# Two-layer attention and expert kernel: tokens in the rows of the accumulating bank, late output links, and two experts moved into the tail of layer 1's attention

## Chip, cores and metric

One NeuronCore of a Trainium2 chip runs the whole kernel. The metric is device time in microseconds of one launch; lower is better.

## The reference, cut to what matters

The input is `x` of 8 batches x 512 tokens x 128 features. Every batch goes through two layers by itself. Each layer adds an attention and a feed-forward network of 8 experts, both computed from the same normalised `x`:

```python
x = L0_attn_x                                   # (8, 512, 128)
xn = _layernorm(x)
x = x + _L0_attn_ref(xn, ...) + _L0_ffn_ref(xn, ...)
xn = _layernorm(x)
x = x + _L1_attn_ref(xn, ...) + _L1_ffn_ref(xn, ...)
```

Layer 0's attention has 16 heads of width 64 in windows of 64 tokens, plus 16 learned keys and values per head; its input is normalised once more (`hn`). Layer 0's experts are all computed and mixed by routing weights: `sum_e w[t,e] * (silu(x Wg[e]) * (x Wu[e])) Wd[e]`, where the weights come from a sigmoid, a band test and a top-2 fallback over 8 values per token. Layer 1's attention has 16 heads of width 8 with rotary position and a causal mask over all 512 tokens. Layer 1's network picks one expert per token by argmax: `gelu(x W1[e] + b1[e]) W2[e] + b2[e]`.

## The kernel before, in words

The program is written out by hand for each engine: one stream for TensorE (`block.tensor`), ScalarE, GpSimd (POOL), VectorE (DVE) and SyncE (SP, which issues all DMAs). Nothing is scheduled by a planner; the order on each engine is the order of the code, and each engine waits for named semaphores. `PER` (line 68) holds how often each semaphore is raised per batch.

TensorE writes into 7 PSUM banks that go round, and an eighth, `ysum` (line 264), that accumulates. `claims()` (line 117) lists every use of the seven banks in TensorE's order together with the semaphore that frees it; `bank_plan()` (line 227) hands out the bank that was used longest ago. A `claim` in the TensorE stream waits until the former user of that bank is done. Six banks go round while a bank is held for layer 1's weighted values.

For a batch `b` the order on TensorE is as follows.

- **Layer 0**, in two halves `a` of 8 heads (line 661). Scores against the learned keys (lines 667 and 668), four tiles of scores (lines 676 and 680) that ScalarE exponentiates (line 904) and POOL masks (line 1032), then two experts (`expert0`, line 606: one broadcast of the routing weights `wb`, three products for `gate`, three for `up`), the denominators (lines 691 and 696), and so on, with the queries of the second half, the rough scores that give the maxima (`rough0`, line 531), the weighted values (line 657) and the other experts between. For an expert, ScalarE makes a tanh (`tanh0`, line 881) and DVE three elementwise products (`glu_fn`, lines 1293, 1296 and 1300).
- Twenty-six products per batch go into `ysum`: eight of `down0` (line 621), eight of `out0` (line 631), eight of `down1` (line 626), the bias `b2` (line 745) and the output projection of layer 1 (line 840). The weight matrix is the stationary operand and 512 tokens stream past it, so that `ysum` has features in its rows and tokens in its columns. It is therefore copied to `yT` by ScalarE (lines 922 and 968) and turned back by four transposes (`turn`, line 505, called in lines 719 and 843) into a bank, from which DVE adds it to the residual (lines 1344 and 1437).
- **Layer 1**. A loop of 69 slots (line 808, `SLOTS`). Slot `s` issues rough scores job `s` (lines 769 to 775; 44 jobs, so slots 0 to 43), scores job `s - 19` (line 787) and, three slots later, the weighted values of a finished tile (line 803). ScalarE's exponentials (line 958) go into a ring of 8 buffers, POOL masks them (line 1050). DVE takes the maxima of the rough jobs (line 1398).
- In the same slots lies the next batch's routing. Slot 44 turns `xn` (`TURN_X`), slot 46 multiplies by the router (`TURN_Z`, line 567), DVE's routing steps start in slot 47 (`route_zone`) and go on in slots 51 to 59 (`split_x`, then `ROUTE_AT` = 52 and on). These are 37 short steps of DVE, each waiting for the one before.

After the last slot TensorE turns layer 0's maxima for the next batch, makes two tiles of values, turns the attention's output (`ocT`), makes two more tiles, multiplies by `wo1` (line 840), turns the routing weights (`wT`) and turns `y1`. SP then stores the output, and loads the maxima rows (`rows0`) and the inputs of the next batch.

Of the kernel before, what the change touches and what calls it, by code (L numbers as in the profile page):

```python
# [16 lines left out]
P = 128  # L17
BATCH = 8
# [32 lines left out]
def sized_jobs(widths, order):  # L51
# [22 lines left out]
    "pm_scores": 2, "pm_probs": 2, "pt_zeroed": 2, "scores_made": 8, "probs_made": 16, "probs_masked": 16,  # L74
# [3 lines left out]
    "y0_copied": 1, "y0_turned": 1, "x1_ready": 1,  # L78
# [6 lines left out]
    "out1_added": 1, "hidden_made": 8, "gelu_made": 8, "down1_added": 8, "y1_copied": 1, "y1_turned": 1,  # L85
# [11 lines left out]
TURN_X, TURN_Z = 44, 46  # L97
ROUTE_AT = 52
# [5 lines left out]
LAST_DOWN = 14  # L104

# [11 lines left out]
def claims():  # L117
# [40 lines left out]
    add(0, "wT", "wT_copied", 1)  # L158
    for b in range(BATCH):
        more = b + 1 < BATCH  # L160
        for a in range(2):
            add(b, ("pm_scores", a), "pm_probs", a + 1)
            for t in range(NT):
# [3 lines left out]
            expert(b, 4 * a)  # L167
            expert(b, 4 * a + 1)
            add(b, ("den", a), "rden_made", a + 1)
            if a == 0:  # L170
                q_jobs(b, 1, range(HH))
            expert(b, 4 * a + 2)
            spread_jobs(b, a)
            if a == 0:
                rough_jobs(b, 1)
            pv_jobs(b, a)
# [7 lines left out]
        add(b, "y0", "x1_ready", 1)  # L184
# [13 lines left out]
        for slot in range(SLOTS):  # L198
# [6 lines left out]
            if slot in EXPERT_AT:  # L205
                add(b, ("hidden", EXPERT_AT[slot]), "gelu_made", EXPERT_AT[slot] + 1)
            if slot == TURN_X and more:
                add(b + 1, "xT", "xT_copied", 1)
            if slot == TURN_Z and more:
                add(b + 1, "z", "route0", 1)  # L210
            for g in range(NG):
# [4 lines left out]
        if more:  # L216
            add(b + 1, ("maxT", 0), "maxT_copied", 1)
            v_jobs(b + 1, 0, range(2))
        add(b, "ocT", "ocT_copied", 1)
        if more:  # L220
            v_jobs(b + 1, 0, range(2, NT))
            add(b + 1, "wT", "wT_copied", 1)
        add(b, "y1", "out_ready", 1)
# [21 lines left out]
START = {"stored": 1, "y1_turned": 1, "y1_copied": 1}  # L245
# [3 lines left out]
def build(nc, ins, out):  # L249
    plan = PLAN  # L250
    with ExitStack() as ctx:
# [56 lines left out]
        QS8 = QS[:, 0:2, :, :].rearrange("p a h t -> p (a h) t")  # L308
# [48 lines left out]
        yT = act[:, 0, :]  # L357
# [41 lines left out]
        def _(sp):  # L399
# [17 lines left out]
            def rows0(up, a):  # L417

                sp.wait_ge(sem["maxT_copied"], up("maxT_copied", a + 1))
                sp.dma_start(mrows0[a].rearrange("j h t -> (j h) t"), mT).then_inc(sem["max_stored"], 16)  # L420
                sp.wait_ge(sem["max_stored"], up("max_stored", 16 * (a + 1)))
                sp.dma_start(QS8[MROW:MROW + 2, :, :], mrows0[a]).then_inc(sem["max_rows"], 16)


# [1099 lines left out]
```

## Time and profile before

| what | value |
|---|---|
| three timed runs | 1342.46, 1336.09, 1341.89 us; median 1341.89 |
| the profiled execution's own time | 1339.7 us |
| its span, first to last instruction | 1338.0 us |
| TensorE busy | 87% of the span (its weight loads 52%) |
| VectorE, ScalarE, GpSimd busy | 63%, 42%, 23% |
| mean granted TensorE clock | 0.974 |
| chain that ended last | PE 56%, DVE 25%, DMA 7%, ACT 5%, issue 3%, POOL 2% |

The 1.7 us between the span and the time lie around the instructions. Batches repeat: the addition at line 1344 starts at 145.94 us in batch 0, 303.07 in batch 1, 460.30 in batch 2 and 617.32 in batch 3, so a batch takes about 157 us. Starts below are microseconds from the start of the span. A float32 matmul stands in the records as two instructions. A matmul's end is modelled; how long TensorE is held is better read from the start of one instruction to that of the next.

### The profile page before, as it was taken

To read this page: it belongs to the slowest core of one execution; us is meant where nothing else is said; L and a number is where in the kernel's file an instruction comes from. 1 tells how busy PE (TensorE), PEld (TensorE's weight loads), DVE (VectorE), ACT (ScalarE), POOL (GpSimd) and SP (SyncE) were. 2 spreads that over 40 slices of the span, in tenths; PEclk is the share of its full clock that TensorE was granted. 3 is DMA by queue.
4 is the path that set the end of the run, shared out by engine and by line. 5 is a ranking of instruction groups with operands and counts; after the bars stand their busy time and mean duration, and the time that the engine had idled before them with its cause. 6 is when DMAs were issued, how large, how long until landed. Compare 5 with 4: busy or idle time off the path is not lost.

```text
span 1338.0 us, 24287 instructions
## 1 busy us (share of the span) xinstructions
PE 1165.2 (87%) x9488; PEld 698.8 (52%) x9488; DVE 846.5 (63%) x1895; ACT 556.9 (42%) x1001; POOL 303.3 (23%) x599
## 2 busy tenths in 40 slices
PE   2589988999889998899889998899988998889877
PEld 2456544656445654556446554465644565455543
DVE  7854686647854587545865478564775459754563
ACT  0243336333554336533364334633355432653135
POOL 6121014220250104310142202412034110421013
PEclk9889999999999999999999999999999999999898
DMA  6000120003000030000300012000300003000030
GB/s 240 17 1 3 41 56 16 13 1 83 15 26 2 1 84 14 26 2 24 73 3 25 2 61 37 26 3 1 83 15 26 2 1 84 14 18 2 28 69 10
DMA packets 34625, 41.82 MB, mean 31 GB/s; under 512 B 3560, under 2 KB 29296, under 8 KB 34480
## 3 DMA queue, kind: packets, MB, share of 16 engines
q1 hardware_dynamic: 34512, 40.27, 11.3%
q8 instruction: 76, 1.25, 0.4%
q14 instruction: 37, 0.30, 0.1%
HBM read 25.06 MB, written 15.20 MB: 30 GB/s over the span
## 4 chain that ended last, share of the span: by engine, by line
PE 56%; DVE 25%; DMA 7%; ACT 5%; issue 3%; POOL 2%; SPq 1%; POOLq 0%; DVEq 0%; ACTq 0%
DMA KS<-scratch 5%; PE banks L501 5%; PE banks L502 5%; PE banks L503 5%; PE banks L657 4%; PE banks L621 4%; DVE mx L1398 4%; PE banks L510 4%; PE banks L775 3%; PE banks L631 3%; PE banks L803 3%; PE banks L787 3%; PE banks L680 3%; PE banks L696 2%; POOL big L1032 2%
## 5 line engine op out<-in xcount | busy, mean ns | idle before, releaser
L1398 DVE TENSOR_REDUCE mx<-banks 128x1 f32<-128x384 f32 (+3 forms) x352 | 204.1, 631 | 46.5 <-PE banks L775 44.7
L958 ACT ACTIVATE big<-banks 128x512 f32<-128x512 f32 (+1 forms) x352 | 176.9, 560 | 121.6 <-PE banks L787 119.0
L1050 POOL TENSOR_SCALAR_AFFINE_SELECT big<-big 128x128 f32<-128x128 f32 (+2 forms) x352 | 123.0, 350 | 447.1 <-ACT big L958 437.2
L851 ACT ACTIVATE big<-banks 128x512 f32<-128x512 f32 x192 | 113.9, 599 | 126.8 <-PE banks L503 113.2
L1032 POOL TENSOR_SCALAR_AFFINE_SELECT big<-big 64x512 f32<-64x512 f32 x128 | 83.9, 655 | 344.3 <-ACT big L904 329.5
L775 PE MATMUL banks<-KS,QS 96*128 96x384 bf16 (+3 forms) x512 | 117.4, 300 | 0.0
L787 PE MATMUL banks<-QS,KS 98*128 98x256 bf16 (+3 forms) x512 | 113.1, 300 | 3.8 <-DMA QS<-mrows 3.8
L1293 DVE SCALAR_TENSOR_TENSOR glu<-act,banks 128x512 f32<-128x512 f32 x64 | 43.9, 686 | 108.8 <-ACT act L888 107.2
L803 PE MATMUL banks<-big 128*32 128x512 f32 (+3 forms) x1024 | 95.5, 445 | 13.4 <-POOL big L1050 13.1
L939 ACT ACTIVATE act<-banks,small 128x512 f32<-128x512 f32 x64 | 44.0, 688 | 142.2 <-PE banks L503 142.2
L1308 DVE TENSOR_TENSOR oT<-banks,spread 128x512 f32<-128x512 f32 x64 | 44.3, 692 | 91.9 <-PE banks L631 62.7
L888 ACT ACTIVATE act<-banks 128x512 f32<-128x512 f32 x64 | 38.3, 599 | 147.3 <-PE banks L503 147.1
L904 ACT ACTIVATE big<-banks 64x512 f32<-64x512 f32 x128 | 75.9, 593 | 14.0 <-PE banks L680 11.2
L621 PE MATMUL banks<-glc,wd 128*128 128x512 f32 x128 | 70.3, 631 | 6.5 <-DVE glc L1300 6.5
L772 PE MATMUL banks<-mask,identb 128*128 128x128 bf16 x384 | 74.4, 221 | 0.0
L501 PE MATMUL banks<-hTs,aq 128*128 128x512 f32 x128 | 56.0, 438 | 15.2 <-DVE gpm L1264 15.2
L626 PE MATMUL banks<-act,w 128*128 128x512 f32 x128 | 66.8, 603 | 0.0
L680 PE MATMUL banks<-big,hT 128*64 128x512 f32 x256 | 65.9, 594 | 0.0
L787 PEld LDWEIGHTS banks<-QS,KS 98*128 98x128 bf16 x512 | 44.9, 99 | 39.5 <-issue 13.4
L1122 DVE CAST big<-big 128x512 f16<-128x512 f32 x128 | 50.2, 425 | 21.1 <-ACT big L851 20.9
L631 PE MATMUL banks<-oT,wo 128*128 128x512 f32 x128 | 61.8, 605 | 0.4
L657 PEld LDWEIGHTS banks<-big 128*64 128x64 f32 x1024 | 55.6, 137 | 12.1 <-issue 12.1
(237 smaller groups left out, 2287.8 us busy)
## 6 DMA issues: line engine op xcount, KB each, us to landing
scratch<-big SPq DMA_DIRECT2D x16, 384.0 KB, 2.6
QS<-scratch SPq DMA_DIRECT2D x32, 192.0 KB, 3.8
KS<-scratch SPq DMA_DIRECT2D x32, 192.0 KB, 5.1
scratch<-big SPq DMA_DIRECT2D x16, 256.0 KB, 2.2
xin<-in_x SPq DMA_DIRECT2D x8, 256.0 KB, 3.5
x<-in_x SPq DMA_DIRECT2D x8, 256.0 KB, 3.2
scratch<-big SPq DMA_DIRECT2D x16, 128.0 KB, 1.8
out<-hn SPq DMA_DIRECT2D x8, 256.0 KB, 2.5
```

The costliest lines, as they stand in the source:

```text
L501: pe.matmul(o, w[0], m[0], start=first, stop=False, skip_group_check=True)
L621: pe.matmul(ysum, wd[:, e, :], glc[:, e % 2, :], start=(e == 0), stop=(e == NE - 1), skip_group_check=True).then_inc(sem["down0_added"], 1)
L657: mm = pe.matmul(o[DH0 * r:DH0 * (r + 1), P * t:P * (t + 1)], v[:, t, DH0 * h:DH0 * (h + 1)], PT[:, t, h, :], start=False, stop=True, skip ...
L680: mm = pe.matmul(o[SEG * w:SEG * (w + 1), :].rearrange("p (h q) -> p h q", h=HH), hT[:, k:k + SEG], q32[:, :, k:k + SEG], start=False, sto ...
L775: mm = pe.matmul(o[:, w * j:w * (j + 1)], QS[0:MROW, g % LOADED, h0 + j, P * t:P * (t + 1)], KS[0:MROW, g % LOADED, h0 + j, 0:w], start=Fa ...
L787: mm = pe.matmul(o[:, w * j:w * (j + 1)], KS[0:MROW + 2, g % LOADED, h0 + j, P * i:P * (i + 1)], QS[0:MROW + 2, g % LOADED, h0 + j, P * i: ...
L803: mm = pe.matmul(o[32 * h:32 * h + 32, P * i:S], v1[:, i, GH * g + h, :], ring[:, (NEJ * g + n) % RING, w * (h - h0):w * (h - h0 + 1)], st ...
L851: scalar.activation(dst, src, ACT.Copy).then_inc(sem[done], 1)
L958: scalar.activation(ring[:, m % RING, 0:w * k], bank(b, ("scores1", m))[:, 0:w * k], ACT.Exp)\
L1032: pool.affine_select(out=block_, in_=block_, compare_op=ALU.is_ge, fill=0.0, base=0, pattern=[[0, HH], [1, SEG]], channel_multiplier=-1).t ...
L1050: pool.affine_select(out=block_, in_=block_, compare_op=ALU.is_ge, fill=0.0, base=0, pattern=[[0, k], [1, P]], channel_multiplier=-1).then ...
L1398: dve.reduce_max(mx1[:, 0, t, h0:h0 + k], bank(b, ("rough1", slot))[:, 0:w * k].rearrange("p (h k) -> p h k", h=k), AX)\
```

## The change

- **Form of the accumulating products.** A new `add_product` computes each of the 26 products as four: 128 tokens are the stationary operand and the 128x128 weight matrix streams past. `ysum` then has tokens in its rows. The two ScalarE copies to `yT`, the two sets of four transposes, and the banks `y0` and `y1` go away; DVE adds `ysum` itself.
- **Output links late.** The turn of layer 1's attention output, its copy and its product with `wo1` are issued in the next batch: the turn behind the scores of the learned keys, the product behind the four score tiles. The store of the output follows from there.
- **Experts 0 and 1 of the next batch early.** Their TensorE work lies in slots 55 and 60, tanh and DVE's products in slots 57 and 62. For that the next batch's turn of `xn`, its router product and its routing steps move to slots 33, 34 and 43 to 51, and the turn of the routing weights to slot 53. Layer 0's first half then has four queries where the two experts were, and expert 2 behind the rough scores.
- **Maxima rows.** They are turned in slot 15, stored during the loop, and loaded when the third head group is done (into buffers 1 and 2 of `QS` in place of 0 and 1). POOL clears `PT` in two parts.

```diff
-TURN_X, TURN_Z = 44, 46
-ROUTE_AT = 52
+TURN_X, TURN_Z = 33, 34
+TURN_MAX = 15
+ROUTE_AT = 44
+TURN_W = 53
+FIRST_AT = {55: 0, 60: 1}
+TANH_AT = {57: 0, 62: 1}
...
+            def add_product(tokens, w, first, last):
+
+                for t in range(NT):
+                    mm = pe.matmul(ysum[:, P * t:P * (t + 1)], tokens[:, P * t:P * (t + 1)], w, start=(first and t == 0), stop=last,
+                                   skip_group_check=True)
+                return mm
...
-                    pe.matmul(ysum, wd[:, e, :], glc[:, e % 2, :], start=(e == 0), stop=(e == NE - 1),
-                              skip_group_check=True).then_inc(sem["down0_added"], 1)
+                    if e == 0 and b:
+                        pe.wait_ge(sem["out_ready"], up("out_ready", 0))
+                    add_product(glc[:, e % 2, :], wd[:, e, :], e == 0, e == NE - 1).then_inc(sem["down0_added"], 1)
...
+                    if a == 0 and b:
+                        turn_out1(up_last, claim_last)
...
-                    expert0(4 * a)
-                    expert0(4 * a + 1)
+                    if a == 0 and b:
+                        add_out1(up_last)
+                    if a == 0:
+                        queries(up, claim, 1, range(CH))
+                    else:
+                        expert0(up, claim, 4)
+                        expert0(up, claim, 5)
...
-                    down0(4 * a)
                     if a == 0:
-                        queries(up, claim, 1, range(HH))
-                    expert0(4 * a + 2)
-                    spreads0(a)
-                    if a == 0:
+                        queries(up, claim, 1, range(CH, HH))
+                        down0(0)
+                        spreads0(0)
                         rough0(up, claim, 1)
+                        expert0(up, claim, 2)
...
-                turn(claim("y0"), lambda t: yT[:, P * t:P * (t + 1)],
-                     lambda t: pe.wait_ge(sem["y0_copied"], up("y0_copied", 1)) if t == 0 else None).then_inc(sem["y0_turned"], 1)
...
+                    if slot == TURN_MAX and more:
+                        turn_maxima0(up_next, claim_next, 0)
                     if slot == TURN_X and more:
                         turn_x(up_next, claim_next)
                     if slot == TURN_Z and more:
                         route_product(up_next, claim_next)
+                    if slot == TURN_W and more:
+                        turn_weights(up_next, claim_next)
+                    if slot in FIRST_AT and more:
+                        expert0(up_next, claim_next, FIRST_AT[slot])
...
                 if more:
-                    turn_maxima0(up_next, claim_next, 0)
-                    values0(up_next, claim_next, 0, range(2))
-                turn(claim("ocT"), lambda t: o1v[:, t, :, :].rearrange("p h d -> p (h d)"),
-                     lambda t: pe.wait_ge(sem["o1_ready"], up("o1_ready", NG)) if t == 0 else None).then_inc(sem["ocT_made"], 1)
-                if more:
-                    values0(up_next, claim_next, 0, range(2, NT))
-                pe.wait_ge(sem["ocT_copied"], up("ocT_copied", 1))
-                pe.matmul(ysum, wo1, ocT, start=False, stop=True, skip_group_check=True).then_inc(sem["out1_added"], 1)
-                if more:
-                    turn_weights(up_next, claim_next)
-                turn(claim("y1"), lambda t: yT[:, P * t:P * (t + 1)],
-                     lambda t: pe.wait_ge(sem["y1_copied"], up("y1_copied", 1)) if t == 0 else None).then_inc(sem["y1_turned"], 1)
+                    values0(up_next, claim_next, 0, range(NT))
+                else:
+                    turn_out1(up, claim)
+                    add_out1(up)
...
+                    if slot in TANH_AT and more:
+                        tanh0(b + 1, TANH_AT[slot])
...
-                copy(up, yT, ysum, "down0_added", NE, "y0_copied")
...
+                    if more and slot == TURN_MAX + 1:
+                        turned_maxima0(b + 1, 0)
+                    if more and slot == TURN_W:
+                        copy_weights(b + 1)
+                    if more and slot in TANH_AT:
+                        glu_fn(b + 1, TANH_AT[slot])
...
-                dve.wait_ge(sem["y0_turned"], up("y0_turned", 1))
+                dve.wait_ge(sem["down0_added"], up("down0_added", NE))
                 dve.wait_ge(sem["residual_loaded"], up("residual_loaded", 16))
-                dve.tensor_tensor(x1[:, :, :], x[:, :, :], bank(b, "y0").rearrange("p (t d) -> p t d", t=NT), ALU.add)\
+                dve.tensor_tensor(x1[:, :, :], x[:, :, :], ysum.rearrange("p (t d) -> p t d", t=NT), ALU.add)\
```

What the numbers of slots do to the streams is shown at three places. First TensorE before the change, at the end of the loop of slots: the last weighted values (L803, output `banks` from `big`, the ring), the turn of those values (from `oT`), the turn of layer 0's maxima (from `mpx`), and the first values of the next batch (`wv`, `hTs`).

```order
L803 MATMUL banks<-big 32x384 [waits probs1_masked]
L803 MATMUL banks<-big 32x384 x3
L803 MATMUL banks<-big 32x256 [waits probs1_masked]
L803 MATMUL banks<-big 32x256 x3
L803 MATMUL banks<-big 32x128 [waits probs1_masked]
L803 MATMUL banks<-big 32x128 x3
L510 MATMUL banks<-small,oT 128x128 [waits pv1_copied,probs1_made]
L510 MATMUL banks<-small,oT 128x128 x3
L510 MATMUL banks<-identb,mpx 128x128 [waits max0,pv1_copied]
L510 MATMUL banks<-identb,mpx 128x128 x3
```

Now TensorE after the change, from slot 53: the turn of the routing weights (from `wpx`), scores jobs 35 and 36 (L833 is the old line 787), weighted values (L849, the old 803), and expert 0 (L617 is the old 609).

```order
L535 MATMUL banks<-identb,wpx 128x128 [waits route0,probs1_made]
L535 MATMUL banks<-identb,wpx 128x128 x3
L833 MATMUL banks<-QS,KS 128x512 [waits probs1_made]
L849 MATMUL banks<-big 32x128 [waits probs1_masked]
L849 MATMUL banks<-big 32x128 x3
L833 MATMUL banks<-QS,KS 128x512 [waits probs1_made]
L617 MATMUL banks<-wT,selw 128x512 [waits wT_copied,probs1_made]
L526 MATMUL banks<-xTs,wg 128x512 [waits x_splits,probs1_made]
```

The turn now stands ahead of nine scores jobs (35 to 43), and waits for all 37 routing steps (`route0`). A few rows on, behind expert 0, stand the scores jobs 37 to 41 and expert 1:

```order
L833 MATMUL banks<-QS,KS 128x384 [waits wT_copied]
L833 MATMUL banks<-QS,KS 128x384 [waits probs1_made] x2
L849 MATMUL banks<-big 32x512 [waits probs1_masked]
L849 MATMUL banks<-big 32x512 x3
L833 MATMUL banks<-QS,KS 128x384 [waits glu_c]
L833 MATMUL banks<-QS,KS 128x256 [waits glu_a]
L833 MATMUL banks<-QS,KS 128x256
L617 MATMUL banks<-wT,selw 128x512 [waits wT_copied,glu_b]
```

Scores job 40 gets the bank that held expert 0's `wb`, and so waits for the last of DVE's three products (`glu_c`). Third, DVE after the change, from the end of slot 43 (the first rows are the split of `xT` and the copy of the turned maxima; the L1457 rows ahead of them are the old line 1398):

```order
L1134 CAST xTs<-xT 128x512 [waits xT_copied,max1_parts]
L1136 TENSOR_TENSOR xTs<-xT,xTs 128x512 [waits x_splits]
L1470 COPY glc<-banks 8x512 [waits max1_stored1,maxT1_made]
L1217 TENSOR_SCALAR rt<-rt 128x32 [waits route_tanh]
L1218 SCALAR_TENSOR_TENSOR rt<-rt 128x32 [waits route0]
L1445 RECIPROCAL rdn<-banks 128x32 [waits o1_turned,route0]
L1449 TENSOR_TENSOR spread<-banks,rdn 128x4x32 [waits o1_ready]
L1449 TENSOR_TENSOR spread<-banks,rdn 128x4x32
L1223 TENSOR_TENSOR rt<-rt 128x32 [waits route_exp]
```

All routing steps from here on stand behind the last reduction of the rough scores, as before; the split and the first two steps moved ahead of the normalisation (L1445).

## Rows read from the trace of the kernel before

**Rows 1.** Timeline, TensorE, batch 2's tail (start us, duration us, line, instruction, [idle <-releaser]).
```profile
522.61 0.95 PE L567 MATMUL banks<-small,xT 128*128 128x8 f32 x8
...
526.74 0.60 PE L787 MATMUL banks<-QS,KS 98*128 98x512 bf16 x2
...
533.65 1.09 PE L803 MATMUL banks<-big 128*32 128x256 f32 x16 [0.29 <-POOL big L1050]
...
535.55 0.63 PE L510 MATMUL banks<-small,oT 128*128 128x128 f32 x4 [0.81 <-ACT oT L851]
...
540.26 0.63 PE L510 MATMUL banks<-small,spread 128*128 128x128 f32 x4 [2.40 <-DVE spread L1390]
...
545.56 0.41 PE L676 MATMUL banks<-QS,neg 98*64 98x512 bf16 x2
```

**Rows 2.** Timeline, DVE, the same stretch: last reduction, copy, normalisation, routing steps.
```profile
520.15 0.69 DVE L1398 TENSOR_REDUCE mx<-banks 128x1 f32<-128x512 f32 x1 [0.37 <-PE banks L775]
...
522.54 0.41 DVE L1411 COPY glc<-banks 8x512 bf16<-8x512 bf16 x1 [0.98 <-PE banks L510]
...
522.88 0.34 DVE L1386 RECIPROCAL rdn<-banks 128x32 f32<-128x32 f32 x1
...
524.38 0.54 DVE L1086 CAST xTs<-xT 128x512 fp32r<-128x512 f32 x1
...
528.46 0.19 DVE L1175 TENSOR_TENSOR rt<-rt 128x32 f32<-128x32 f32 x1 [0.48 <-ACT rt L869]
...
535.20 1.47 DVE L1211 TENSOR_SCALAR rt<-rt 128x32 f32<-128x32 f32 x1
```

**Rows 3.** Timeline, exponentials of the tail; experts 0 and 1; DVE's products.
```profile
528.26 2.69 ACT L958 ACTIVATE big<-banks 128x512 f32<-128x512 f32 x6
...
549.99 0.39 PE L609 MATMUL banks<-wT,selw 128*128 128x512 bf16 x1
...
551.61 0.39 PE L609 MATMUL banks<-wT,selw 128*128 128x512 bf16 x1
...
552.51 0.69 DVE L1293 SCALAR_TENSOR_TENSOR glu<-act,banks 128x512 f32<-128x512 f32 x1 [1.29 <-ACT act L888]
...
554.02 0.69 DVE L1300 TENSOR_TENSOR glc<-glu,banks 128x512 f32<-128x512 f32 x1
```

**Rows 4.** The page's costliest groups: ScalarE's tanh.
```profile
L888 ACT ACTIVATE act<-banks 128x512 f32<-128x512 f32 x64 | 38.3, 599 | 147.3 <-PE banks L503 147.1
```

**Rows 5.** Timeline, TensorE, layer 0's first half: denominators, rough scores, turned maxima.
```profile
553.85 1.96 PE L696 MATMUL banks<-big,esel 128*32 128x128 f32 x64
...
566.34 0.40 PE L536 MATMUL banks<-gpm,hT 128*128 128x128 f16 x4 [1.12 <-DVE glc L1300]
...
574.44 0.40 PE L510 MATMUL banks<-identb,mpx 128*128 128x128 bf16 x4
```

**Rows 6.** Timeline, end of layer 0 in batch 3: last product, turn, addition.
```profile
614.75 1.12 PE L621 MATMUL banks<-glc,wd 128*128 128x512 f32 x2 [0.78 <-DVE glc L1300]
...
616.65 0.63 PE L510 MATMUL banks<-small,act 128*128 128x128 f32 x4 [0.78 <-ACT act L851]
...
617.32 0.69 DVE L1344 TENSOR_TENSOR x<-x,banks 128x512 f32<-128x512 f32 x1 [2.62 <-PE banks L510]
```

**Rows 7.** Busy time in stretches, of L626 alone, then of L734 alone; PEclk last but two.
```profile
481.27:482.13 0.86, 0.86 (x2) 0.19 (x1) 1.00 0.97 349
...
1100.56:1101.45 0.89, 0.86 (x7) 0.89 (x8) 1.00 0.00 0
```

**Rows 8.** Stretches, all engines, granted clock (third from the end); then TensorE's timeline at batch 3's boundary.
```profile
698.70:702.40 3.70, 3.70 (x11) 2.83 (x12) 0.30 (x1) 1.59 (x3) 0.00 (x0) 0.56 0.03 9
...
1275.20:1278.90 3.70, 0.25 (x2) 0.16 (x3) 0.00 (x0) 0.00 (x0) 0.00 (x0) 1.00 1.05 193
1279.30:1282.70 3.40, 3.40 (x14) 2.33 (x12) 1.89 (x3) 0.66 (x1) 0.00 (x0) 0.51 0.75 110
...
705.58 0.41 PE L676 MATMUL banks<-QS,neg 98*64 98x512 bf16 x2
```

More of the change, by code:

```diff
@@ L104 @@
 LAST_DOWN = 14
+LAST_HIGH = 1 + max(EXP_JOBS[m % NEJ][0] for m in range(NEJ * (NG - 1), NEJ * NG) if m % RING >= RING // 2)
 def maxima_slot(g):
@@ L158, in claims @@
     add(0, "wT", "wT_copied", 1)
+    expert(0, 0)
+    expert(0, 1)
     for b in range(BATCH):
@@ L210, in claims @@
                 add(b + 1, "z", "route0", 1)
+            if slot == TURN_W and more:
+                add(b + 1, "wT", "wT_copied", 1)
+            if slot in FIRST_AT and more:
+                expert(b + 1, FIRST_AT[slot])
             for g in range(NG):
@@ L464, in _ @@
                     rows_group(g)
+                    if g == 0 and more:
+                        store_rows0(upto(b + 1), 0)
                     if g + 2 >= LOADED and g + 2 < NG:
@@ L818, in _ @@
                         down1(NE - 1)
+                    if slot == TURN_MAX and more:
+                        turn_maxima0(up_next, claim_next, 0)
                     if slot == TURN_X and more:
@@ L822, in _ @@
                         route_product(up_next, claim_next)
+                    if slot == TURN_W and more:
+                        turn_weights(up_next, claim_next)
+                    if slot in FIRST_AT and more:
+                        expert0(up_next, claim_next, FIRST_AT[slot])
                     for g in range(NG):
@@ L898, in _ @@
                     scalar.activation(ppm[:, :], bank(b, ("pm_scores", a)), ACT.Exp).then_inc(sem["pm_probs"], 1)
-                    scalar.wait_ge(sem["pt_zeroed"], up("pt_zeroed", 2))
+                    if a == 0 and b:
+                        copy(upto(b - 1), ocT, bank(b - 1, "ocT"), "ocT_made", 1, "ocT_copied")
+                    scalar.wait_ge(sem["pt_zeroed"], up("pt_zeroed", 4))
                     for t in range(NT):
@@ L963, in _ @@
                 if more:
-                    values0(b + 1, 0, range(2))
-                copy(up, ocT, bank(b, "ocT"), "ocT_made", 1, "ocT_copied")
-                if more:
-                    values0(b + 1, 0, range(2, NT))
-                copy(up, yT, ysum, "out1_added", 1, "y1_copied")
+                    values0(b + 1, 0, range(NT))
+                else:
+                    copy(up, ocT, bank(b, "ocT"), "ocT_made", 1, "ocT_copied")
         @block.gpsimd
@@ L1432, in _ @@
                         route_parts(up_next)
[L1433 to L1438 removed]
+                if not more:
+                    add_output(up)
 SETUP_KEYS = 1
```

209 lines of the change are left out of this document (116 added, 93 removed).

## The prediction, made before the changed kernel was run

> **What bounds the kernel now.** I read the page first: TensorE is busy 87% of the span, DVE 63%, and the chain that ended last is TensorE's for 56% and DVE's for 25%. So time is won only where TensorE stands still or its work shrinks. Then I went through batch 2's timeline for the places where TensorE waits; the other batches repeat it. The largest is the boundary of two batches [rows 1]: the last weighted values are issued at 533.65, and layer 0's scores start only at 545.56. Inside, TensorE waits 2.40 us for DVE at 540.26, with the attention's output behind DVE's routing steps. In layer 0's first half there is one wait of 1.12 us [rows 5], and at its end two of 0.78 us around the copy and turn of `y0` [rows 6]. The tail of the slot loop (TensorE has no rough scores after slot 43) looks idle enough for two experts. Whether it is depends on when their routing weights exist, and that is DVE's matter [rows 2].
>
> **The form of the products.** One 128x512 float32 product holds TensorE for 0.86 us. Four products of the new shape (128x128 stationary, 128 columns past it) already exist at line 734: eight weight loads and their matmuls took 0.89 us at full clock [rows 7]. So each of the 26 products per batch costs 0.03 to 0.04 us more, 1.0 us per batch; the ends are nothing (where a product hides beside a wait) and 1.3 us. The Trainium skill ("TensorE: Matmul & The Clock Gate", LDWEIGHTS) has a load's time set by its 128 columns, about 107 ns. By that estimate eight loads take 0.86 us and the new form would cost nothing; the row decides for 1.0.
>
> **The turn of `y0`.** After the last product at 614.75 (0.86 us) come a wait of 0.78, four transposes at 616.65 and, at 617.32, the addition [rows 6]. Now DVE can add from about 615.85, and TensorE's next queries start at 615.6 instead of 617.0. The normalisation behind the addition feeds TensorE soon after, so I take 1.4 us per batch as won, in all eight. The last batch wins about the same once more at its end, where `y1`'s copy and turn go (1.5 us).
>
> **The tail, in batch 2's time.** Turn of `xn` and router product move from slots 44 and 46 into slots 33 and 34, where TensorE is busy: 0.4 us for four transposes, 0.8 for the router product [rows 1], something for the copy between. I take 1.3 us of delay for the last rough job (ends 0.3, if waits there absorb it, and 1.8). Its reduction, at 520.15 before [rows 2], starts at 521.45. From there DVE works without a break:
> - reduction and three steps for the maxima 1.4 us, to 522.85; split of `xT` 1.26 (0.54 + 0.69 and gaps), copy of the turned maxima 0.41, two routing steps 0.45: to 524.95. ScalarE's route exponentials stand before its exponential 26 and wait for these two steps, but catch up later.
> - normalisation 0.8 us (begun at 522.88 before), to 525.75.
> - thirty-two routing steps. Twenty-seven of them lie between 528.46 and 535.20: 0.25 us each, so 8.0 us, to about 533.7. The first of the last five, a tensor_scalar at 535.20, took 1.47 us beside POOL's clearing of `PT`; that overlap is gone, as the clearing is now later than the routing. The Trainium skill ("SBUF — State Buffer") describes a port that such a DVE instruction and a POOL instruction hold one at a time, and the trace agrees.
>
> TensorE's slot 53 was reached at about 527 (scores jobs 33 and 34 start at 526.74 [rows 1]) and should now be reached near 529. There stands the turn of the weights, which needs all 37 steps. **TensorE waits from about 529 to 533.7, and nine scores jobs stand behind it**, so ScalarE, POOL and the values run dry too. Then:
> - turn and scores jobs 35, 36 with values: 535.0. Expert 0 takes 1.62 us on TensorE (distance of two experts, [rows 3]): 536.6. Jobs 37 to 39 and values: 537.9.
> - Job 40 needs expert 0's `wb` bank. ScalarE makes exponentials 37 and 38 (0.45 us each, six in 2.69 [rows 3]) and the tanh (0.60 [rows 4]): 538.4. DVE's three products take 2.2 us (552.51 to 554.71 [rows 3]): 540.65. **A second wait of 2.7 us.**
> - Job 41, expert 1 (1.62), jobs 42 and 43, values, the last exponentials and masks: values done at 545.1, copied 545.8, turned 546.3. Four tiles of values 2.8 us ((1.62 - 0.21)/2 = 0.70 for a triple of products), scores of the learned keys 1.1, turn of the output 0.4: layer 0's scores start at 550.65 instead of 545.56, 5.1 us later.
>
> **What it gives back.** From there to the turn of layer 0's second maxima were 28.9 us (545.56 to 574.44). Two experts are gone (3.24) and so is the wait of 1.12; expert 2 now stands behind the rough scores. The late output product comes in (0.86). POOL's masks hold the denominators as before (main part at 553.85, 8.3 us after the scores began [rows 5]); the four queries and the late product fill that time as the experts did. Balance 5.1 - 3.5 = 1.6 us later. The turn of the maxima in slot 15 and its copy on DVE, busy there with reductions, cost some 0.3 us; storing and loading the maxima rows during the loop is off the path. SP's queue has the next input load ahead of the output store; both are early. In place of the store DVE's addition waits, but nothing needs it before the first `down0`.
>
> **The clock.** At 1275.20 to 1278.90 TensorE did next to nothing for 3.7 us, and the stretch from 1279.30 was granted 0.51, which is 1.2 GHz. At batch 3's boundary, after the wait of 2.4 us, 698.70 to 702.40 was granted 0.56 [rows 8]; the scores came 6.9 us after the turn at 698.70, where batch 2 had 5.3 (540.26 to 545.56): 1.6 us. The two new waits, 4.7 and 2.7 us, lie among sparse work, so I expect one such fall in each of seven tails, 1.6 us each. Ends: none, and two per tail (3.2 us). The Trainium skill ("TensorE: Matmul & The Clock Gate", the HAM clock gate) says that idleness of TensorE brings the slow rate back; the rows above agree.
>
> **Sum.** Per boundary 1.6 + 0.3 - 1.4 + 1.0 = 1.5 us, seven times 10.5. Last batch: 1.0 - 1.4 - 1.5 = -1.9. Batch 0's first half loses its wait, -1.1. Clock: 7 x 1.6 less about two falls that boundaries had before (batch 3's and, I assume, one more) = 8. Total 15.5 us on the profiled execution's 1339.7: **1355 us**. That time is 2.2 below the median of the runs shown, 1341.89, so against the median it is 1.0% slower. Own range of this case: clock ends, form and delay of the rough job give 1341 to 1374.
>
> **Rivals.** (A) *The tail hides the experts.* Decides if the weights exist when TensorE reaches slot 53, near 529: DVE would have to be 4.7 us earlier. For it: before, TensorE stood still for a good part of slots 53 to 65 (526.74 to 535.55 for some 4 us of work). Against it: thirty-six dependent steps behind the last reduction. If the waits are half as long as summed and the clock doesn't fall: 1.5 - 3.7 = -2.2 per boundary, 7 x -2.2 - 3.0 = -18, so 1321. With no wait at all, scores would start 3.8 us before 545.56, and 3.5 come back as above: -7.4 per boundary, about 1285. (B) *It cancels.* The early turns cost 0.3 instead of 1.3 and the clock doesn't fall beyond what it did: 7 x 0.5 - 3.0 = +0.5, 1340. (C) *Two falls of the clock per tail*: 11 us more than my sum, 1366. The two waits are 3 us apart, so nothing in the rows excludes it.
>
> **Chances.** A measurement of this kernel tells about 0.5% from no change. My case and C together 0.55 (C 0.12 of it), B 0.20, A 0.25. Faster by over 0.5%: 0.25. Within: 0.20. Slower by over 0.5%: 0.55. Range for 8 in 10: down into A to 1316, since one in ten is left below; up to C with some more, 1372.
>
> **What would show it.** In the changed profile: TensorE idle at the turn of `wpx` behind DVE for 3 us or more in each of seven tails; scores job 40 idle behind DVE's `glc` product for 2 to 3 us; half clock inside the tails; scores of the next batch 16 to 18 us after the turn of `wpx`; no wait at `y0`'s place, with the addition 1.2 us behind the last product; 0.89 us for four products; no wait at the rough scores of the first half. It is wrong if the turn of `wpx` waits under 1 us, or if the bound of the tail is ScalarE with TensorE's wait inside it.

## The result and the profile after

The changed kernel takes 1363.69 us (median of four runs, 1362.84 to 1370.93) against 1341.39 for the kernel before (four runs): ratio 1.0187, 95% interval 1.015 to 1.0224. It is slower, by 1.5 to 2.2% by the interval (the two medians alone are 1.7% apart; a fifth run, outside the median, took 1365.62). The profiled execution is the longest of the four, 1370.93 us, 31.2 above the profiled one of before. The page of the changed kernel:

```profile
span 1369.2 us, 26556 instructions
...
PE 1183.6 (86%) x10578; PEld 825.5 (60%) x10672; DVE 818.1 (60%) x1895; ACT 545.7 (40%) x985; POOL 308.1 (23%) x615
...
PEclk7699999999989999999989999899998999989899
```

TensorE is busy 18 us longer than before and in a smaller share of the span; in the third line the tenths of its clock drop to 8 once in most batches. Its waits, over all batches (total, times, longest):

```profile
PE banks L535 <- DVE wpx L1263: 35.9, 8, 5.1
...
PE banks L821 <- DMA KS<-scratch: 15.8, 11, 2.1
...
PE banks L833 <- DVE glc L1284: 15.0, 7, 2.4
```

The first and the last are new: the turn of the routing weights (line 535) waits for DVE's last routing step in each of the seven tails (the eighth time is batch 0's), and a scores job waits for expert 0's third product. Both are in TensorE's timeline of batch 2's tail, which answers to [rows 1]:

```profile
539.46 0.64 PE L849 MATMUL banks<-big 128*32 128x256 f32 x8
544.50 0.58 PE L535 MATMUL banks<-identb,wpx 128*128 128x128 bf16 x4 [4.40 <-DVE wpx L1263]
...
546.50 0.99 PE L526 MATMUL banks<-xTs,wg 128*128 128x512 f32 x1
...
552.62 0.56 PE L833 MATMUL banks<-QS,KS 98*128 98x384 bf16 x3 [2.37 <-DVE glc L1284]
...
558.14 0.63 PE L535 MATMUL banks<-small,oT 128*128 128x128 f32 x4 [0.81 <-ACT oT L895]
...
563.02 0.41 PE L716 MATMUL banks<-QS,neg 98*64 98x512 bf16 x2
```

DVE's timeline shows why, as [rows 2] did for the kernel before: from the start of the last reduction it works without a break until the end of the last of 37 steps, 11.75 us later. The tensor_scalar step that took 1.47 us beside POOL's clearing takes 0.18 us here (543.28), so the prediction was right to drop that overlap.

```profile
532.60 0.69 DVE L1457 TENSOR_REDUCE mx<-banks 128x1 f32<-128x512 f32 x1 [0.37 <-PE banks L821]
...
537.10 0.25 DVE L1225 TENSOR_SCALAR rw<-rw 128x4 f32<-128x4 f32 x1
...
543.28 0.18 DVE L1259 TENSOR_SCALAR rt<-rt 128x32 f32<-128x32 f32 x1
...
544.16 0.19 DVE L1263 TENSOR_TENSOR wpx<-rt,wpx 128x32 bf16<-128x32 f32 x1
...
551.87 0.69 DVE L1284 TENSOR_TENSOR glc<-glu,banks 128x512 f32<-128x512 f32 x1
```

The clock, in stretches of all engines (granted clock third from the end): first TensorE's wait in batch 2 and what follows it, then a stretch between the two waits of batch 3.

```profile
541.00:544.50 3.50, 0.00 (x1) 0.03 (x1) 2.84 (x16) 0.00 (x0) 0.00 (x0) 0.95 0.00 0
544.50:547.70 3.20, 3.20 (x17) 1.80 (x19) 0.41 (x1) 1.19 (x2) 0.59 (x2) 0.52 0.02 5
...
707.50:711.00 3.50, 3.50 (x9) 1.94 (x8) 0.00 (x0) 0.76 (x3) 0.29 (x1) 0.50 0.00 0
```

0.50 is 1.2 GHz: the expert after the idle time is computed at half the rate. Added up over one-microsecond stretches, TensorE stood at that rate for 61 us in the seven tails (3.4 us in batch 2, 6.8 in batch 0, 10.2 in the others), against 6.8 us before. And there is a fall that I hadn't looked for, in slot 22 of the loop, in six batches (20 us in all); here batch 2's:

```profile
512.35 0.38 PE L535 MATMUL banks<-identb,mpx 128*128 128x128 bf16 x4 [1.59 <-DVE mpx L1465]
```

And the stretch behind it:

```profile
513.70:517.00 3.30, 3.30 (x15) 0.79 (x14) 1.23 (x3) 1.04 (x3) 0.88 (x3) 0.53 0.02 5
```

By stages, as means of the seven batches that have a successor (us; each from the first instruction of the kind to the next):

| stretch | before | after |
|---|---|---|
| x1 addition to the last reduction of the slot loop | 60.3 | 63.6 |
| last reduction to layer 0's scores | 25.9 | 32.3 |
| scores to the turn of the second maxima | 28.9 | 25.1 |
| that turn to the next x1 addition | 42.6 | 41.6 |
| batch | 157.7 | 162.5 |

7 x 4.85 = 34.0, less 0.6 ahead of the first addition and 2.2 behind the last: 31.2.

### The profile page after: what moved, and what is told of

Read it like the earlier page. It is cut to its first block, busy times and chain, and to the rows that moved or that the text cites. A ratio compares the mean times of both kernels' runs of the same rounds, so it can differ in the third digit from the quotient of the medians.

```text
span 1369.2 us, 26556 instructions
## 1 busy us (share of the span) xinstructions
PE 1183.6 (86%) x10578; PEld 825.5 (60%) x10672; DVE 818.1 (60%) x1895; ACT 545.7 (40%) x985; POOL 308.1 (23%) x615
## 3 DMA queue, kind: packets, MB, share of 16 engines
q8 instruction: 85, 1.39, 0.4%
## 4 chain that ended last, share of the span: by engine, by line
PE 63%; DVE 24%; DMA 6%; issue 4%; ACT 2%; POOL 1%; SPq 1%; DVEq 0%; POOLq 0%; ACTq 0%
PE banks L542 10%; PE banks L526 7%; PE banks L527 6%; PE banks L528 6%; DVE mx L1457 5%; PE banks L695 4%; PE banks L720 4%; PE banks L821 4%; DMA KS<-scratch 4%; PE banks L833 4%; PE banks L849 3%; PE banks L535 3%; PE banks L741 2%; DMA scratch<-big 2%; PE banks L818 1%
## 5 line engine op out<-in xcount | busy, mean ns | idle before, releaser
L1457 DVE TENSOR_REDUCE mx<-banks 128x1 f32<-128x384 f32 (+3 forms) x352 | 206.9, 634 | 59.2 <-PE banks L821 57.6
L833 PE MATMUL banks<-QS,KS 98*128 98x256 bf16 (+3 forms) x512 | 125.5, 322 | 16.8 <-DVE glc L1284 15.0
L821 PE MATMUL banks<-KS,QS 96*128 96x384 bf16 (+3 forms) x512 | 121.3, 306 | 20.6 <-DMA KS<-scratch 15.8
L849 PE MATMUL banks<-big 128*32 128x512 f32 (+3 forms) x1024 | 101.2, 469 | 7.0 <-POOL big L1099 5.5
L833 PEld LDWEIGHTS banks<-QS,KS 98*128 98x128 bf16 x512 | 46.3, 103 | 60.2 <-DVE glc L1284 21.5
L542 PE MATMUL banks<-wd,glc 128*128 128x128 f32 x512 | 70.6, 281 | 6.4 <-DVE glc L1284 6.4
L542 PEld LDWEIGHTS banks<-wd,glc 128*128 128x128 f32 x512 | 64.5, 191 | 17.9 <-DVE glc L1284 12.4
L542 PEld LDWEIGHTS banks<-w,act 128*128 128x128 f32 x512 | 66.7, 192 | 6.8 <-ACT act L987 2.3
L542 PE MATMUL banks<-w,act 128*128 128x128 f32 x512 | 68.6, 277 | 0.0
L542 PE MATMUL banks<-wo,oT 128*128 128x128 f32 x512 | 63.9, 278 | 0.0
```

Source lines behind the costliest of these rows:

```text
L542: mm = pe.matmul(ysum[:, P * t:P * (t + 1)], tokens[:, P * t:P * (t + 1)], w, start=(first and t == 0), stop=last, skip_group_check=True)
L821: mm = pe.matmul(o[:, w * j:w * (j + 1)], QS[0:MROW, g % LOADED, h0 + j, P * t:P * (t + 1)], KS[0:MROW, g % LOADED, h0 + j, 0:w], start=Fa ...
L833: mm = pe.matmul(o[:, w * j:w * (j + 1)], KS[0:MROW + 2, g % LOADED, h0 + j, P * i:P * (i + 1)], QS[0:MROW + 2, g % LOADED, h0 + j, P * i: ...
L849: mm = pe.matmul(o[32 * h:32 * h + 32, P * i:S], v1[:, i, GH * g + h, :], ring[:, (NEJ * g + n) % RING, w * (h - h0):w * (h - h0 + 1)], st ...
L1457: dve.reduce_max(mx1[:, 0, t, h0:h0 + k], bank(b, ("rough1", slot))[:, 0:w * k].rearrange("p (h k) -> p h k", h=k), AX)\
```

## Experiments

The experiments ran on three chips. Each ratio is to the kernel before on the same chip, where its median was 1341.6, 1340.7 and 1340.6 us; where two experiments are compared by their medians, the chips may differ. Each kernel does the whole computation. The diffs show the lines that say what moved.

**Late** moves the turn and the experts to where their inputs are.

```diff
-TURN_W = 53
-FIRST_AT = {55: 0, 60: 1}
-TANH_AT = {57: 0, 62: 1}
+TURN_W = 60
+FIRST_AT = {63: 0, 65: 1}
+TANH_AT = {64: 0, 67: 1}
```

> The changed kernel with three constants altered: the turn of the routing weights moves from slot 53 to 60, the experts from slots 55 and 60 to 63 and 65 (no scores job is issued behind them), their tanh and products to 64 and 67. Theory 1 (the tail pays for DVE's chain of 37 routing steps, for which TensorE waits 4.4 us with nine scores jobs behind it, and for expert 0's wb bank, 2.4 us): seven slots of scores jobs now run beside that chain, the wait at the turn of wpx falls under 2 us, job 40 waits for nothing, layer 0's scores start 3 to 6 us earlier than in the changed kernel: 7 x 4 = 28 us, so 1336 (1322 to 1345). Theory 2 (what costs is not the place of the two waits but the extra work in the slots: the early turns, the new form of products): within 5 us of 1363.

1307.1 us, ratio 0.9745 (0.9725 to 0.9764): 56.6 us faster than the changed kernel, twice what I expected, and faster than before. Theory 2 falls. TensorE's timeline of batch 2 (the last reduction lay at 513.97, so the turn comes 12.0 us behind it, as late as in the changed kernel):

```profile
524.52 0.56 PE L833 MATMUL banks<-QS,KS 98*128 98x384 bf16 x3
526.01 0.38 PE L535 MATMUL banks<-identb,wpx 128*128 128x128 bf16 x4 [0.93 <-ACT big L1006]
...
527.59 0.58 PE L526 MATMUL banks<-xTs,wg 128*128 128x512 f32 x1
...
535.35 0.50 PE L526 MATMUL banks<-wv,hTs 128*128 128x512 f32 x1 [0.98 <-DVE glc L1284]
...
537.77 0.41 PE L716 MATMUL banks<-QS,neg 98*64 98x512 bf16 x2
```

The turn stands at the same distance, but seven slots of scores and values are done before it; its own wait is 0.93 us and not for DVE, and the scores follow 11.8 us behind it, not 18.5. No tail had half clock, which the expectation had left out of its 4 us per boundary: from the last reduction to the scores late takes 23.8 us in the mean, the changed kernel 32.3.

**Noexp** takes the two experts back into layer 0's first half.

```diff
-TURN_W = 53
-FIRST_AT = {55: 0, 60: 1}
+TURN_W = 99
+FIRST_AT = {}
@@ claims, and the same on each engine
-                q_jobs(b, 1, range(CH))
+                expert(b, 0)
+                expert(b, 1)
```

> The changed kernel with only the two early experts undone: experts 0 and 1 and the turn of the routing weights are back behind the slot loop and in layer 0's first half; tokens in rows, early turns of the maxima, of xn and of the routing product and the late output links stay. Theory 1: the waits of 4.4 and 2.4 us go and 3.24 us of experts come back per boundary; scores start 7 us earlier than in the changed kernel, 3.5 are lost behind them, clock falls in the tail go too (1.6 to 3 us each boundary): 7 x (3.5 + 2) = 38 less 5 for the early turns left in place, 1330 to 1342, near or under the kernel before. Theory 2: above 1352, since the early turns and the form are still there.

1304.6 us, ratio 0.9728 (0.9699 to 0.9756). The early experts cost 59 us in the changed kernel; placed late they cost 2.5: the scores come 4.0 us later than in noexp, and 3.2 are given back. The 2.5 us are within the spread of noexp's own four runs (1301.6 to 1307.7), so even well placed the two experts gain nothing that can be measured. But I expected 1330 to 1342, so the rest of the change brings some 37 us, not few. The next runs take that apart.

**Form** is the kernel before with the new form of its 26 products, and without the turns of `y0` and `y1`.

```diff
-                    pe.matmul(ysum, w2[:, e, :], act[:, e % 2, :], start=False, stop=False, skip_group_check=True)\
-                        .then_inc(sem["down1_added"], 1)
+                    add_product(act[:, e % 2, :], w2[:, e, :], False, False).then_inc(sem["down1_added"], 1)
```

> The kernel before with the form of products alone: 26 products per batch as four of 128x128 with the tokens in rows, no copy and turn of y0 and y1. By my sum: 8 x (1.0 - 1.4) - 1.5 = -4.7 us against the kernel before, so 1337 (1331 to 1342); the addition of x1 comes 1.2 us behind the last product. If the weight loads don't hide (1.3 us more per batch instead of 1.0, or a fall of the clock beside them): 1342 or more. If they hide wholly: 8 x -1.4 - 1.5 = -12.7, 1329.

1323.1 us, ratio 0.9864 (0.9847 to 0.9882): 18 us won where I expected 4.7. Four of the new products hold TensorE 0.89 us, one of the old ones 0.86, as in the sum. The largest thing that I had left out is the turn of `y1` in each of the seven boundaries. In batch 2 layer 0's scores now start 1.39 us behind the turn of `wpx`:

```profile
541.15 0.63 PE L507 MATMUL banks<-small,spread 128*128 128x128 f32 x4 [2.41 <-DVE spread L1381]
...
543.91 0.39 PE L507 MATMUL banks<-identb,wpx 128*128 128x128 bf16 x4
...
545.30 0.41 PE L676 MATMUL banks<-QS,neg 98*64 98x512 bf16 x2
```

Before it was 2.57 us: 1.2 us per boundary, 8.3 in all. Some 5 us are left. The rest of a batch is 1.2 us shorter in the mean where the sum had 0.4, about 5.5 us in seven: from the scores to the turn of the second maxima it takes 28.9 us with either form, so the 1.0 us per batch that I had put on the products hardly shows. The added loads hide beneath the matmuls nearly whole. The Trainium skill ("TensorE: Matmul & The Clock Gate", LDWEIGHTS) puts a load at about 107 ns, by which estimate the eight would be free; measured are 0.03 us for a product taken by itself.

**Links** adds to form the late output link (`ocT` turned and added behind the next batch's scores). It isn't quite alone, as the expectation has it: expert 2 stands behind the rough scores, the maxima's rows are loaded when the third head group is done, and POOL clears `PT` in two parts, as in the changed kernel.

```diff
-TURN_X, TURN_Z = 33, 34
-TURN_MAX = 15
-ROUTE_AT = 44
+TURN_X, TURN_Z = 44, 46
+TURN_MAX = 99
+ROUTE_AT = 52
@@ noexp, and the first maxima are turned, stored and loaded behind the slot loop
```

> As oldroute, and the turn, storing and loading of layer 0's first maxima back behind the slot loop: beside the form, only the late output link is left of the change. The form alone took 1323.1. Theory 1 (the output link's turn, copy and product behind the first scores save the wait for the attention's output, about 1.5 to 2 us per boundary): 1323 - 7 x 1.7 = 1311 (1307 to 1318), but the maxima's DMA of some 4 us may stand open, since no output work is left to cover it: then 1318 to 1330. Rival (the early maxima are what saves, by freeing DVE and SP at the boundary): 1320 to 1326.

1306.4 us, ratio 0.9751 (0.9712 to 0.9791): 16.7 us less than form, 2.4 per boundary. That this equals the wait of 2.41 us in the rows above is chance. That wait is gone, and so is the one of 1.1 us at the rough scores, and no boundary has half clock (form had it in four of seven, at 1.45 us each). Against this TensorE now waits for the maxima's rows (waits of the whole run), 1.7 us per boundary:

```profile
PE banks L714 <- DMA QS<-mrows: 12.2, 7, 2.4
```

**Oldroute** has that cover back: the turn of the maxima in slot 15, the routing as before.

```diff
-TURN_X, TURN_Z = 33, 34
-ROUTE_AT = 44
+TURN_X, TURN_Z = 44, 46
+ROUTE_AT = 52
@@ against noexp
```

> The kernel of noexp with the turn of xn and the routing product back in slots 44 and 46 and the routing steps from slot 52 on. It prices the early routing without the experts. Theory 1 (the early turns take 1.3 us from the slots but DVE's chain ends 9 slots earlier, so that the attention's output doesn't queue behind it): the wait of some 2.4 us at the boundary comes back and 1.3 us in the slots go: 1304.6 + 7 x (1 to 2) = 1312 to 1319. Rival (the late output link already hides that wait, so the early turns are a cost alone): 1304.6 - 7 x 1.3 = 1295.

1295.6 us, ratio 0.9656 (0.9635 to 0.9678). 10.8 us less than links, 1.55 per boundary. It is a balance: from the last reduction to the scores the profiles are 2.7 us apart (the DMA wait of 1.7 us and the turn with its copy are gone), and the last reduction comes 1.3 us later. And the rival holds, not theory 1: without experts that need them, the early turns cost 9.0 us and bring nothing.

**Turnsonly** moves the two turns, not DVE's steps.

```diff
-TURN_X, TURN_Z = 44, 46
+TURN_X, TURN_Z = 33, 34
@@ against oldroute
```

> The kernel of oldroute with only the turn of xn and the routing product in slots 33 and 34, the routing steps still from slot 52 on. noexp, with both early, is 9.0 us slower than oldroute. My prediction put 1.3 us per batch on the turns themselves: 1295.6 + 9 = 1304.6 (1302 to 1307). Rival (DVE's routing steps between the last reductions and the maxima, from slot 44 on, are what costs): 1294 to 1298.

1303.7 us, ratio 0.9714 (0.969 to 0.9737): 8.1 of the 9 us are the turns in TensorE's busy slots, 1.2 per batch. That is the net price. In batches 0, 1 and 3, which have no half clock in the loop in either profile, the last reduction comes 1.9 us later than in oldroute, where the prediction had 1.3, and the stretch behind it is 0.4 us shorter in the mean. DVE's early steps cost some 0.9 in all, less than these medians can tell apart.

**W53late** leaves the turn in slot 53 and moves only the experts.

```diff
-FIRST_AT = {55: 0, 60: 1}
-TANH_AT = {57: 0, 62: 1}
+FIRST_AT = {63: 0, 65: 1}
+TANH_AT = {64: 0, 67: 1}
```

> The changed kernel with only the experts moved, from slots 55 and 60 to 63 and 65; the turn of the weights stays in slot 53 with its wait of 4.4 us for DVE. The version with the turn in slot 60 took 1307.1, the changed kernel 1363.7. Theory 1 (the first wait costs most, since nine scores jobs and the exponentials stand behind it, and it brings the half clock): it waits 4.4 us as before, 7 x 4.4 = 31 us and half-clock stretches of 3.4 us per tail, 1338 to 1352; the second wait (bank of wb) is gone. Rival (the second wait and the experts among the scores jobs cost most): 1310 to 1325.

1348.8 us, ratio 1.0059 (1.0041 to 1.0077). Theory 1 holds. Against late only one turn of four transposes stands seven slots earlier, and it costs 41.7 us; the second wait, with the experts among the scores jobs, makes the other 14.9 (the ten runs of w53late spread over 8 us, so these two prices are good to a few us).

**W53fill and warm** ask what of it is the clock: four products fill the wait, in w53late and in the changed kernel. Their sums are overwritten by the turn.

```diff
+                o = claim("wT")
+                for _ in range(fill):
+                    pe.matmul(o, wd[:, 0, :], cos[:, :], start=True, stop=True)
@@ the turn goes into o; in the slot loop
-                        turn_weights(up_next, claim_next)
+                        turn_weights(up_next, claim_next, fill=4)
```

> The kernel of w53late (turn of the weights in slot 53, experts at 63 and 65; 1348.8 us) with four 128x512 float32 products ahead of the turn, 3.4 us that fill its wait of 4.5 us; late (turn in slot 60) takes 1307.1. It parts those 41.7 us into the wait with the jobs behind it and the clock. If the clock makes half of it (6.8 us at half clock in five of seven tails, 1.7 to 3.4 us each): 1329 to 1338. If the wait and the jobs behind it make nearly all: 1343 to 1350. If the clock makes nearly all: 1307 to 1315.

> The changed kernel with four 128x512 float32 products ahead of the turn of the routing weights in each of the seven tails, into the bank that the turn then overwrites: 3.4 us of TensorE's wait of 4.4 us are filled. It measures the clock by itself. If the idle wait makes the clock fall: the half-clock stretches behind the turn (544.5 to 547.7 in batch 2, two in other tails) go or shrink, 1.6 to 3 us per tail, 1343 to 1352. If the sparse work behind it, or the second wait, makes it fall: the same half-clock stretches, within 3 us of 1363; if the fill comes at half clock itself it delays the turn by up to 2 us, 1363 to 1377.

W53fill takes 1335.6 us (0.9956, 0.994 to 0.9972), 13.2 less than w53late by doing more work. Warm takes 1351.8 (1.0083, 1.0061 to 1.0106), 11.9 less than the changed kernel. TensorE's timeline of batch 2 in w53late, and the stretch behind its turn:

```profile
537.42 0.58 PE L535 MATMUL banks<-identb,wpx 128*128 128x128 bf16 x4 [4.38 <-DVE wpx L1263]
...
543.53 0.85 PE L849 MATMUL banks<-big 128*32 128x384 f32 x8 [0.28 <-POOL big L1099]
```

```profile
537.50:540.90 3.40, 3.31 (x21) 1.17 (x24) 0.41 (x1) 1.91 (x5) 0.85 (x3) 0.50 0.02 5
```

The same two views of w53fill:

```profile
530.55 3.70 PE L605 MATMUL banks<-cos,wd 128*128 128x512 f32 x8
534.93 0.40 PE L535 MATMUL banks<-identb,wpx 128*128 128x128 bf16 x4 [0.68 <-DVE wpx L1266]
...
539.54 0.85 PE L852 MATMUL banks<-big 128*32 128x384 f32 x8 [0.28 <-POOL big L1102]
```

```profile
534.40:538.00 3.60, 2.51 (x25) 0.91 (x25) 0.82 (x4) 2.34 (x5) 1.17 (x4) 1.00 0.00 0
```

The same jobs take 4.6 us behind the filled wait and 6.1 behind the empty one. Half clock in the seven tails: 41 us in w53late, none in w53fill, 10 in warm. So of the 41.7 us about 13 are the clock and 28 the wait itself with the jobs behind it. The Trainium skill ("TensorE: Matmul & The Clock Gate", Loop structure matters more than you think) says that a long wait between matmuls sends TensorE to the lower rate; the traces agree, with this price.

**Tmax28** asks whether the turn of the maxima in slot 15 belongs to the fall of the clock in slot 22.

```diff
-TURN_MAX = 15
+TURN_MAX = 28
@@ against noexp; SP
-                    if g == 0 and more:
+                    if g == 1 and more:
                         store_rows0(upto(b + 1), 0)
                     if g + 2 >= LOADED and g + 2 < NG:
```

> The kernel of noexp (early experts undone, 1304.6 us) with the turn of layer 0's first maxima in slot 28 instead of 15. Theory 1 (the turn in slot 15 makes DVE late for the maxima in slot 22, TensorE waits 1.6 us there and its clock falls some 45 us behind the x1 addition in four of seven batches): that half-clock stretch goes, the last reduction comes 1 to 1.5 us earlier than 63.1 us behind the addition, 1296 to 1301. Rival (the stretch belongs to the wait in slot 22, which the form alone has as well, and to chance): it stays in some batches, within 3 us of 1304.6.

1317.8 us, ratio 0.983 (0.9798 to 0.9861), 13 us slower: both theories fail. The half clock 45 us behind the addition is gone, but another came at 56 us in three batches, behind a wait for keys. SP's own waits, TensorE's, and its timeline in batch 3 show it:

```profile
SPq L436 <- DVE gmT L1192: 19.9, 7, 3.4
...
PE banks L814 <- DMA KS<-scratch: 28.5, 16, 2.9
```

```profile
659.11 0.38 PE L814 MATMUL banks<-mask,identb 128*128 128x512 bf16 x1 [2.34 <-DMA KS<-scratch]
```

SP waits 2.8 us in each batch for the maxima's copy before it may store them, and the load of group 3's keys stands behind that store in its queue. TensorE waits for keys 28.5 us in the whole run, where noexp has 16.7: 12 of the 13 us.

**Tmax28b and tmax9** test this on oldroute: the store behind that load, and an earlier slot.

```diff
-TURN_MAX = 15
+TURN_MAX = 28
@@ tmax28b, SP
                         load_group(g + 2)
+                    if g == 1 and more:
+                        store_rows0(upto(b + 1), 0)
```

```diff
-TURN_MAX = 15
+TURN_MAX = 9
@@ tmax9, SP
+                    if g == 0 and more:
+                        store_rows0(upto(b + 1), 0)
                     rows_group(g)
-                    if g == 0 and more:
-                        store_rows0(upto(b + 1), 0)
```

> The kernel of oldroute (1295.6 us: form, late output link and the early turn of the maxima, no early experts, routing at its place of before), with the turn of the maxima in slot 28 and its store behind the load of group 3 in SP's queue. With the store ahead of that load the same move had cost 13 us against noexp. Theory 1 (there SP waited 2.8 us per batch for the maxima's copy, and the keys of group 3 came that much later): with the order turned nothing waits, 1291 to 1297, and no half clock some 56 us behind the addition. Rival (slot 28 itself is the bad place for DVE or TensorE): 1303 to 1309.

> The kernel of oldroute with the turn of the maxima in slot 9 instead of 15, its store ahead of the first group's rows in SP's queue. If the turn in slot 15 makes the wait in slot 22 worse (half clock 45 us behind the addition in three of seven batches): 1290 to 1294. If only the number of jobs ahead matters: 1295.6 within 3. If the store delays the first rows in SP's queue as in tmax28: 1300 or more.

Tmax28b takes 1285.4 us, ratio 0.9594 (0.9575 to 0.9612); tmax9 1287.8, ratio 0.9604 (0.9589 to 0.9618). Both beat slot 15 by some 8 to 10 us, and neither has half clock in the slot loop, where oldroute had 10 us and noexp 14. TensorE waits 18.3 us for keys in tmax28b, as in oldroute (18.0). Tmax28 and tmax28b also differ in where the routing stands, so the order of the store isn't tested quite alone. Tmax28b beats both kernels of this study; it is 5.7% faster than the changed one.

TensorE's timeline in tmax28b's batch 2 (addition at 444.21):

```profile
522.72 0.40 PE L535 MATMUL banks<-identb,wpx 128*128 128x128 bf16 x4
...
524.03 0.60 PE L535 MATMUL banks<-small,spread 128*128 128x128 f32 x4
524.56 0.41 PE L714 MATMUL banks<-QS,neg 98*64 98x512 bf16 x2
```

The scores come 80.4 us behind the addition (85.3 in [rows 1]'s batch), 1.8 behind the turn of the weights, with the output's turn between them and nothing to wait for. A batch takes 150.4 us in the mean instead of 157.7, and the mean clock of the profiled execution is 0.984 (oldroute's 0.977).

| step | median us | against the row above |
|---|---|---|
| before (first comparison) | 1341.4 | |
| form of products, no `y0`, `y1` | 1323.1 | -18.3 |
| late output link, with expert 2's new place (links) | 1306.4 | -16.7 |
| maxima's turn in slot 15 (oldroute) | 1295.6 | -10.8 |
| early turns and routing (noexp) | 1304.6 | +9.0 |
| experts late (late) | 1307.1 | +2.5 |
| turn of the weights in slot 53 (w53late) | 1348.8 | +41.7 |
| experts in slots 55 and 60 (the changed kernel) | 1363.7 | +14.9 |

Each step is priced on top of those above it, and rows from different chips are compared, so a difference of 2 or 3 us says nothing.

## Why the prediction came out as it did

The direction and the mechanism held; the time was 8.7 us too low, and the sum, made on the profiled execution, gave 15.5 where 31.2 were found. Point by point:

- *Bound.* TensorE's standing still decides. Held in the tail: late, w53late and w53fill only move the turn and the experts or fill a wait, and change the time by 13 to 57 us.
- *DVE's chain.* Last reduction to the turn of the weights: 12.25 predicted, 11.9 measured. Wait at the turn: 4.7 predicted, 4.4. Wait for the bank: 2.7 predicted, 2.4 in batch 2, 2.1 in the mean. Turn to scores in batch 2: 16.95 without a fall of the clock plus 1.6 with one, so 18.55; measured 18.52, with one.
- *Early turns.* 1.3 us of delay for the last rough job predicted; turnsonly gives 1.9, and 1.2 net of what comes back behind it.
- *What it gives back.* 3.5 predicted, 3.8 measured.
- *`y0`, form, last batch.* Addition 1.2 us behind the last product, as said (629.88 behind 628.68). 0.89 us for four products, as said. Last batch -1.9 predicted, -2.2 measured. Batch 0's first half: 1.1 predicted, 0.6 measured.
- *The stretch to the last reduction: mis-sized.* It is 3.3 us longer than before, where 1.3 + 0.3 and 9 products of 0.04 make 2.0: 7 x 1.3 = 9 us of the gap. Most of it is the fall behind slot 22, for which the sum had no term. Batch 0, the only one without it, is 1.8 us longer (61.8 against 59.9 from the addition), near the sum; the six with it are 3.5 us longer in the mean. The 0.3 us for the turn in slot 15 were too few as well. Links against oldroute puts 1.3 us on that slot (60.2 to 61.5 us), of which 0.7 stand in the four batches without a fall too; with the turn in slot 28 it is 60.1.
- *The clock: mis-sized, the larger part.* I took one fall per tail, 1.6 us. Only batch 2 had that little. From the turn to the scores the mean is 20.4 us, 3.4 above the sum without falls, so 24 us in seven tails instead of 11. The sum's own base was good: warm's four tails without half clock take 17.2 us, where it had 16.95. Rival C was this, and four of the five runs lie at its 1366 or up to 3 us below.

The two make 9 + 13 = 22 us. DVE's chain, the give-back and the next addition came better by 0.35, 0.3 and 0.3 us per batch, 6.7 off: 15.3 of the 15.7 us that were missing in the sum.

*Rival A* failed as written: TensorE reached slot 53 4.4 us before the weights. Late is what A described, the experts behind scores jobs while DVE finishes; A forecast 1285 to 1321 and late gives 1307. That nearness is in part luck, as the span is wide and its lower end has a slip: with both waits gone the prediction's own figures make 5.1 - 7.4 = -2.3 us to the scores, not -3.8, and so 1295. *Rival B* failed: neither term was small.

The prediction saw one thing poorly that its total hides. It never priced the parts apart, only the tail as one forward sum, and that sum contained -46 us (form, output link, maxima's rows) and +68 (routing, place of the turn, experts). I called the maxima's DMA "off the path", which it is once it lies in the loop, and priced neither that nor the late link; measured one on top of the other they are worth 1.5 and 2.4 us per boundary. Without the table one would drop a change of which three parts are good.

Open: what sets the number of falls per tail, since batch 2 had a third of its neighbours' with the same order of work. And whether slots 9 and 28 differ (2.4 us, within both kernels' intervals).

## What to carry to other kernels

A hole in an engine's timeline is only worth the work whose inputs are there: date the producer's last step, and put the consumer where that date falls, behind everything else that can run (seven slots made 42 us). An idle wait of an in-order engine costs itself, the jobs queued behind it and the clock; four useless products in the wait measure the last by itself. Undo each part of a mixed change alone before judging it, and keep a store that waits for a late operand behind the loads that the next stage needs in the same DMA queue.

## What was not expected of the hardware

- TensorE's clock fell after 1.59 us of idle time in slot 22 (513.70 to 517.00 at 0.53), among jobs that wait for each other. Oldroute's loop had such a fall in three batches; the same loop with the maxima turned elsewhere had it in none.
- Adding 3.7 us of products per tail made the kernel 12 to 13 us faster.
- The setup stood at half clock for 44 us in seven profiles (the changed kernel, form, links and tmax9 among them) and for 14 to 17 in the other seven, and the first x1 addition came at 143.2 to 146.5 us in either: that difference is not on the path.
